# Attention scores as pairs of heads on two 64-row halves of the TensorE array

## The diff under test

Four heads become two pairs. Head pair p has one head on rows 0 to 48 and the other on rows 64 to 112 of the array: 48 rows of scores (the product of the two low parts is left out, and K's two parts are stored in swapped order) and one row for the maximum. The two matmuls of a pair write to different PSUM banks. A mask takes two steps on each half, 128 and 64 columns wide, from 64-row halves of the identity, of a copy with its halves exchanged, and of the masks. A reduction never spans a seam of 512 columns within a head any more: query blocks over 512 keys are reduced in two parts, joined by one small maximum. There are 20 units of maxima in place of 22, and 20 pairs of exponential units (40 exponentials) in place of 38. The program order is a fixed string.

```diff
-    KR = 4 * HD
+    NT = 2
+    NP = QH // NT
+    RT = P // NT
+    KR = 3 * HD
...
     for qb in range(NB):
-        w = (qb + 1) * P
-        n = QH if w <= BANK // 2 else 2 if w <= BANK else 1
-        units1 += [(j, j + n, qb, w) for j in range(0, QH, n)]
+        for k0 in range(0, (qb + 1) * P, BANK):
+            w = min(BANK, (qb + 1) * P - k0)
+            n = min(BANK // w, NP)
+            units1 += [(p, p + n, qb, k0, w) for p in range(0, NP, n)]
...
+                for t in range(NT):
+                    heads = slice((g * QH + t * NP) * HD, (g * QH + (t + 1) * NP) * HD)
+                    for dst, src, hi in ((Q[i], q_scr, 0), (K[i], k_scr, 1)):
+                        sp.dma_start(dst[RT * t:RT * t + 2 * HD, :, cols],
+                                     src[heads, :, toks].rearrange("(p d) a t -> (d a) p t", p=NP)).then_inc(qk_in[i][f], 16)
+                        sp.dma_start(dst[RT * t + 2 * HD:RT * t + KR, :, cols],
+                                     src[heads, hi, toks].rearrange("(p d) t -> d p t", p=NP)).then_inc(qk_in[i][f], 16)
...
+            def select(t, half):
+                return (identb if t == half else identx)[tile(t), :]
...
-                for j in range(j0, j1):
-                    o = s1[u % 2][:, (j - j0) * L // (j1 - j0):]
-                    for k0 in range(0, w, BANK):
-                        k1 = min(k0 + BANK, w)
-                        nc.tensor.matmul(o[:, k0:k1], Q[i][:, j, qb * P:(qb + 1) * P], K[i][:, j, k0:k1],
-                                         start=True, stop=k1 < w)
-                    mm = nc.tensor.matmul(o[:, w - P:w], identb[:, :], mask_q[:, :], start=False, stop=True)
+                for p in range(p0, p1):
+                    o = [s1[u % 2][:, t * BANK + (p - p0) * w:t * BANK + (p - p0 + 1) * w] for t in range(NT)]
+                    diag = k0 + w == (qb + 1) * P
+                    for t in range(NT):
+                        rows = slice(RT * t, RT * t + KR)
+                        mm = nc.tensor.matmul(o[t], Q[i][rows, p, qb * P:(qb + 1) * P], K[i][rows, p, k0:k0 + w],
+                                              start=True, stop=not diag)
+                    if diag:
+                        for t in range(NT):
+                            nc.tensor.matmul(o[t][:, w - P:w], select(t, 0), mask_q[tile(t), :], start=False, stop=False)
+                        for t in range(NT):
+                            mm = nc.tensor.matmul(o[t][:, w - RT:w], select(t, 1), mask_q[tile(t), 0:RT],
+                                                  start=False, stop=True)
...
-                for j in range(j0, j1):
-                    o = s2[u % NS2][:, (j - j0) * w:(j - j0 + 1) * w]
-                    mm = nc.tensor.matmul(o, K[i][:, j, kb * P:(kb + 1) * P], Q[i][:, j, f * BANK + lo:(f + 1) * BANK],
-                                          start=True, stop=not diag)
+                wait(pe, e2_ok, N2 * n + before2[v] + 1)
+                for p in range(p0, p1):
+                    o = [s2[(NT * v + t) % NS2][:, (p - p0) * w:(p - p0 + 1) * w] for t in range(NT)]
+                    for t in range(NT):
+                        rows = slice(RT * t, RT * t + KR + 1)
+                        mm = nc.tensor.matmul(o[t], K[i][rows, p, kb * P:(kb + 1) * P],
+                                              Q[i][rows, p, f * BANK + lo:(f + 1) * BANK], start=True, stop=not diag)
                     if diag:
-                        mm = nc.tensor.matmul(o[:, 0:P], identb[:, :], mask_k[:, :], start=False, stop=True)
+                        for t in range(NT):
+                            nc.tensor.matmul(o[t][:, 0:RT], select(t, 0), mask_k[tile(t), RT:P], start=False, stop=False)
+                        for t in range(NT):
+                            mm = nc.tensor.matmul(o[t][:, 0:P], select(t, 1), mask_k[tile(t), :], start=False, stop=True)
...
             def maxima_end(n, h, i):
+                dve.wait_ge(r1_ok, (N1 + 1) * n + N1)
+                nc.vector.tensor_tensor(mx[:, :, HALF:NB], mx[:, :, HALF:NB], mx2[:, :, :], ALU.max).then_inc(mx_ok, 1)
...
+TENSOR_ORDER = "mmrmrsmrsmmssrsmrsmmsrrmsrsmmsrsmmsrsmmsrsmmsrmsmsrsmrs"
```

More of the change, by code:

```diff
@@ L324, in _ @@
                     wait(act, qk_st[u % NST], 16 * (v // NST))
-                    nc.scalar.activation(qk_h[:, u % NST, 0, :], pmm[u % 4][:, :], ACT.Identity, bias=bias,
+                    nc.scalar.activation(qk_h[:, u % NST, u // KB, :], pmm[u % 4][:, :], ACT.Identity, bias=bias,
                                          scale=QS / (XS * WS)).then_inc(qkf_ok, 1)
@@ L393, in _ @@
                     dve.wait_ge(qkf_ok, v + 1)
-                    nc.vector.tensor_tensor(qk_h[:, u % NST, 1, :], qk_f[:, u % 2, :], qk_h[:, u % NST, 0, :], ALU.subtract
+                    nc.vector.tensor_tensor(qk_h[:, u % NST, 1 - u // KB, :], qk_f[:, u % 2, :], qk_h[:, u % NST, u // KB, :],
+                                            ALU.subtract
                                             ).then_inc(qkl_ok, 1)
@@ L475, in phase_attend @@
     for qb in range(NB):
-        w = (qb + 1) * P
-        n = QH if w <= BANK // 2 else 2 if w <= BANK else 1
-        units1 += [(j, j + n, qb, w) for j in range(0, QH, n)]
+        for k0 in range(0, (qb + 1) * P, BANK):
+            w = min(BANK, (qb + 1) * P - k0)
+            n = min(BANK // w, NP)
+            units1 += [(p, p + n, qb, k0, w) for p in range(0, NP, n)]
     N1 = len(units1)
     groups = [(f, kb, max(kb * P - f * BANK, 0)) for f in range(2) for kb in range((f + 1) * BANK // P)]
-    units2 = []
+    pairs2 = []
     for g, (f, kb, lo) in enumerate(groups):
[L484 to L487, removed]
+        n = min(BANK // (BANK - lo), NP)
+        pairs2 += [(p, p + n, g) for p in range(0, NP, n)]
+    N2, NG = NT * len(pairs2), len(groups)
+    end2 = [sum(g <= b for _p0, _p1, g in pairs2) for b in range(NG)]
     end_av = [sum(f <= b for f, _kb, _lo in groups) for b in range(2)]
@@ L490, in phase_attend @@
     NS2, NPR = 3, 4
-    before2 = [u - NS2 if u >= NS2 else max(v for v in range(N2) if v % NS2 == u) - N2 for u in range(N2)]
+    used2 = [max(u for u in range(N2) if u % NS2 == r) - N2 for r in range(NS2)]
+    before2 = [max(u - NS2 if u >= NS2 else used2[u] for u in (NT * v, NT * v + 1)) for v in range(len(pairs2))]
     assert N1 % 2 == 0 and NG % NPR == 0
@@ L496, in phase_attend @@
         sem = lambda n: ctx.enter_context(nc.semaphore(n))
-        Q = [sb(f"Q{i}", [KR + 1, QH, L], F16) for i in range(2)]
-        K = [sb(f"K{i}", [KR + 1, QH, L], F16) for i in range(2)]
+        Q = [sb(f"Q{i}", [P, NP, L], F16) for i in range(2)]
+        K = [sb(f"K{i}", [P, NP, L], F16) for i in range(2)]
         V = [sb(f"V{i}", [P, NB, QR], F32) for i in range(2)]
@@ L503, in phase_attend @@
         mx = sb("mx", [P, QH, NB], F32)
+        mx2 = sb("mx2", [P, QH, HALF], F32)
         mxT = sb("mxT", [QH * NB, P], F16)
-        zrow = sb("zrow", [QH, BANK], F16)
-        onerow = sb("onerow", [QH, BANK], F16)
+        onerow = sb("onerow", [NP, L], F16)
         oT = sb("oT", [P, 2, BANK], F32)
@@ L510, in phase_attend @@
         identb = sb("identb", [P, P], BF16)
+        identx = sb("identx", [P, P], BF16)
         mask_q = sb("mask_q", [P, P], BF16)
@@ L528, in phase_attend @@
         cst = sem("cst")
+        cst2 = sem("cst2")
+        mx_ok = sem("mx_ok")
         qk_in = [[sem(f"qk_in{i}_{f}") for f in range(2)] for i in range(2)]
         v_in = [sem(f"v_in{i}") for i in range(2)]
-        zr_ok = sem("zr_ok")
         one_in = [sem(f"one_in{i}") for i in range(2)]
@@ L571, in phase_attend @@
         block = ctx.enter_context(nc.Block())
-        QK_DMAS = 16 * 7
-        order = attend_order(units1, units2, groups, before2, P, QH, BANK, NPR)
+        QK_DMAS = 16 * 4 * NT
+        order = attend_order(N1, len(pairs2), NG, end_av)
         @block.sync
@@ L579, in load_qk @@
                 b, g, h, i = n // GPB, n % GPB, n // 2, n % 2
-                wait(sp, s2_ok, N2 * (n - 2) + end2[NG - 1 if f else HALF + HALF - 1] if h else 0)
+                wait(sp, s2_ok, len(pairs2) * (n - 2) + end2[NG - 1 if f else NB - 1] if h else 0)
                 cols = slice(f * BANK, (f + 1) * BANK)
[L582 to L596, removed]
+                toks = slice(b * L + f * BANK, b * L + (f + 1) * BANK)
+                for t in range(NT):
[5 more added lines that the diff above has]
+                                     src[heads, hi, toks].rearrange("(p d) t -> d p t", p=NP)).then_inc(qk_in[i][f], 16)
+                if n < 2 and f == 0:
+                    sp.wait_ge(cst, 4)
+                    for t in range(NT):
+                        r = RT * t + KR
+                        sp.dma_start(K[i][r:r + 1, :, :], onerow[:, :]).then_inc(one_in[i], 16)
             def load_v(n):
@@ L605, in maxima_row @@
                 sp.wait_ge(r1_ok, (N1 + 1) * (n + 1))
```

(148 more changed lines are left out.)

## The program it belongs to

```python
# attention: B = 2, L = 1024, D = 512, 32 heads of 16
q = (x @ Wq.T + bq).reshape(b, l, h, hd).transpose(0, 2, 1, 3)   # k and v alike
scores = jnp.einsum('bhqd,bhkd->bhqk', q, k) / math.sqrt(hd)
scores = jnp.where(causal, scores, -jnp.inf)
att = jax.nn.softmax(scores, axis=-1)
out = jnp.einsum('bhqk,bhkd->bhqd', att, v)
return out @ Wo.T + bo
# whole program
x = x + attn(layernorm(x))
x = x + ffn(layernorm(x))            # weights dequantised from int32
x = x + topk_gated_mlp(layernorm(x)) # the k smallest |silu| zeroed
x = x + ffn(layernorm(x))
```

## Where the time went without the edit

| | before |
|---|---|
| median of 3 runs | 2089.05 us (2088.74 to 2104.59) |
| the profiled execution | 2088.99 us, span 2087.0 us |
| granted TensorE clock over the span | 0.977 |
| TensorE busy, 300 to 400 us | 100.00 us, clock 1.00 |
| VectorE busy, 300 to 400 us | 75.34 us |
| ScalarE busy, 300 to 400 us | 65.76 us |
| GpSimd busy, 300 to 400 us | 52.02 us |
| TensorE busy, 160 to 200 us | 29.32 us, clock 0.50 |

### Profiler output for the unedited kernel

One profiled execution on the slowest core, in us unless ns is written; L12 is line 12 of the kernel. 1 busy time (PEld: TensorE's weight loads), 2 busy tenths in 40 slices (PEclk: granted clock), 3 DMA queues, 4 the chain that ended last, 5 costly groups with the idle time before them and its releaser, 6 DMA issues. The chain is left out here.

```text
span 2087.0 us, 38577 instructions
## 1 busy us (share of the span) xinstructions
PE 1981.2 (95%) x14288; PEld 1237.8 (59%) x14288; DVE 1489.7 (71%) x2440; ACT 1030.7 (49%) x1949; POOL 624.5 (30%) x792
## 2 busy tenths in 40 slices
PE   7997999999999878999999999999999999999989
PEld 3443444444444346777677677675775766757756
DVE  6536777777775231598789889897888889888941
ACT  4321666666667311464564563554645636535511
POOL 4685353555464321012113112120112111111221
PEclk9995999999999889999999999999999999999999
DMA  7764445435443550301302103105030030131000
GB/s 240 220 193 115 116 101 144 112 104 152 115 133 88 178 199 1 109 1 43 121 30 80 56 17 113 55 1 183 2 129 22 35 119 1 55 119 55 11 11 11
DMA packets 129802, 187.38 MB, mean 90 GB/s; under 512 B 44768, under 2 KB 85872, under 8 KB 129664
## 3 DMA queue, kind: packets, MB, share of 16 engines
q1 hardware_dynamic: 122576, 167.37, 26.4%
q0 software_dynamic: 4064, 12.65, 1.9%
q10 hardware_dynamic: 3024, 5.51, 0.7%
HBM read 151.59 MB, written 33.62 MB: 89 GB/s over the span
## 5 line engine op out<-in xcount | busy, mean ns | idle before, releaser
L1344 POOL TENSOR_TENSOR lohi<-h,lohi 128x256 f16<-128x256 f32 x224 | 174.1, 777 | 872.3 <-ACT lohi L1496 872.1
L848 DVE TENSOR_REDUCE mx<-s 128x1 f32<-128x640 f32 (+6 forms) x352 | 352.0, 1028 | 105.2 <-PE s L734 104.6
L1485 ACT ACTIVATE kept<-ax,T 128x1376 f16<-128x1376 f32 x248 | 356.9, 1439 | 122.3 <-DVE T L1559 116.4
L1553 DVE TENSOR_SCALAR_CACHE_REDUCE junk<-ax,T 128x1376 f16<-128x1376 f32 x248 | 406.4, 1639 | 2.7
L827 ACT ACTIVATE pr<-s 128x512 f32<-128x512 f32 (+1 forms) x608 | 309.6, 580 | 164.6 <-PE s L756 108.4
L1382 PE MATMUL ga<-xT_f,w_gate 128*128 128x256 f16 x2688 | 332.8, 274 | 7.6 <-DVE h L1610 4.6
L1392 PE MATMUL acc<-w_down,lohi 128*128 128x512 f16 x1344 | 326.2, 379 | 9.0 <-POOL lohi L1344 8.9
L1382 PE MATMUL ub<-xT_f,w_up 128*128 128x256 f16 x2688 | 331.9, 274 | 0.0
L1382 PEld LDWEIGHTS ga<-xT_f,w_gate 128*128 128x128 f16 x2688 | 263.3, 98 | 79.7 <-DVE h L1610 7.2
L1382 PEld LDWEIGHTS ub<-xT_f,w_up 128*128 128x128 f16 x2688 | 264.0, 98 | 31.4
L732 PE MATMUL s<-K,Q 65*128 65x512 f16 (+3 forms) x768 | 202.4, 342 | 15.3 <-DMA K<-onerow 12.7
(11 more groups left out here) (140 smaller groups left out, 2396.4 us busy)
## 6 DMA issues: line engine op xcount, KB each, us to landing
ring<-wgu_scr SPq DMA_DIRECT2D x64, 688.0 KB, 5.3
ring<-wd_scr SPq DMA_DIRECT2D x24, 768.0 KB, 4.7
wgu_scr<-tk_h POOLq DMA_DIRECT2D x32, 172.0 KB, 2.6
q_scr<-qk_h SPq DMA_DIRECT2D x16, 256.0 KB, 2.9
k_scr<-qk_h SPq DMA_DIRECT2D x16, 256.0 KB, 4.7
v_scr<-v_f SPq DMA_DIRECT2D x16, 256.0 KB, 4.4
Q<-q_scr SPq DMA_DIRECT2D x32, 128.0 KB
K<-k_scr SPq DMA_DIRECT2D x32, 128.0 KB
```

Source lines behind the costliest of these rows:

```text
L848: nc.vector.tensor_reduce(mx[:, j0:j1, qb], scores, AX.X, ALU.max).then_inc(r1_ok, 1)
L1344: nc.gpsimd.tensor_tensor(hT[j % 2][:, 1, :], h[j % 2][:, :], hT[j % 2][:, 0, :], ALU.subtract).then_inc(hl_ok, 1)
L1485: nc.scalar.activation(kept[0][:, :], ax[k % 2][:, 1, :], ACT.Sign, scale=-1.0, bias=TF[:, 1:2], accum_out=cnt[:, 1:2]).then_inc(c1_ok, 1)
L1553: nc.vector.tensor_scalar(junk[:, :], ax[k % 2][:, 0, :], TF[:, 0:1], -float(KZERO), ALU.is_lt, ALU.add, accum_out=cnt[:, 0:1]).then_inc(c ...
```

## Forecast, written ahead of the run

VectorE was to become the limit of attention: 23.5 us busy plus 2.5 us idle make 26.0 us per group in place of 31.16. Over 16 groups that saves 83 us, giving 2006 us, range 1978 to 2040.

## On the chip

Run time went down by 3.0%.

The changed kernel takes 2035.83 us (median of 4 runs, 2031.22 to 2039.37). In its comparison the kernel before took 2096.82 us (median of 4); the ratio of the two is 0.9704, with a 95% interval of 0.9642 to 0.9766. The medians differ by 61.0 us. The profiled executions lie closer together, 2087.0 and 2036.4 us of span: of the runs of before, some take about 2090 us and some about 2105, and the profiled one (2088.99 us) is among the first, while that of the changed kernel (2038.18 us) is the second slowest of its four.

A forecast was written before the change was run, and what follows sets the result against it.

The forecast's parts named there:

- TensorE as the limit before: Attention stage before the change: TensorE is busy without a gap from 200 to 600 us, 31.16 us per group of four heads.
- simultaneous streaming as the source of the gain: Score matmuls in attention: if both row halves stream at the same time, scores fall from 15.8 to 7.9 us per group.
- So VectorE becomes the limit: Attention groups after the change: VectorE, busy 23.5 us per group, sets the pace, against TensorE's 23.3 and ScalarE's 21.
- The period of a group: Attention, one group of four heads: 26.0 us after the change in place of 31.16.
- 2.5 us of idle time: VectorE in each attention group: waits on transposes of the maxima and on score buffers add 2.5 us, giving 26.0.
- The masks: Mask matmuls on TensorE in attention: they keep about 3.8 us per group, with fewer columns but more instructions.
- The products: Four heads' products on TensorE in attention: about 1.07 us per 512 columns, nine times per group, 9.6 us.
- The saving was counted for 16 groups: Attention stage: 16 groups each go from 31.16 to 26.0 us, 83 us less in all.
- The way to the other side: Attention scores: halves don't stream together, scores stay at 15.8 us per group, time about 2113 us; slower by over 1%: 0.09.
- The forecast's reason: Masks in attention, if halves don't stream together: twice as many mask instructions add some 1.5 us per group.
- Forecast saving: Whole kernel: 83 us less, all from attention groups, with all other stages untouched; faster by over 1%: 0.86.

## Looking back

### Why the prediction was right in direction and roughly in size, and wrong in what limits the kernel

The main cause of the measured outcome, 2035.8 us against 2096.8 (ratio 0.9704, 0.9642 to 0.9766), is that the score matmuls of two heads, on 64-row halves of the array, stream at the same time: two of 512 columns take 0.22 us together, what one took before. With the two heads' score matmuls put on the same rows of the array, so that they run one after the other (with single masks as before), and the units and order of the change kept, the kernel took 2120.9 us, 85 us more, and the groups of four heads 32.07 us in place of 26.8. The new units and program order bring nothing while the scores are serial: that kernel is 1.2% slower than the one before. What they add once the halves stream isn't shown.

Point by point, of 2006 us that were forecast (1978 to 2040) and 2035.8 measured:

- TensorE as the limit before, and simultaneous streaming as the source of the gain: right. Its scores were to fall by 7.9 us per group; counted with the waits and tiling changes among them they fell by 6.2 (16.3 to 10.1).
- "So VectorE becomes the limit": this step failed. With each reduction halved, VectorE's busy time fell from 85 to 53 us per 100, and the kernel took 2035.6 us, no less. With each exponential halved it took 2024.9 us, with both halved 2017.4. The shortest group went from 26.45 us to 26.39, 25.71 and 24.80 in these three. What sets the group in its place is TensorE's in-order list: 21.5 us of instructions at the measured distances, and about 5 us of waits and tiling changes between them, of which some 1.7 go when both other engines have half the work. No engine's throughput alone is the limit. About 1.2 of the rest are tiling changes; that the remainder is the handing over of too few score buffers is argued, as no run had more of them.
- The period of a group was forecast at 26.0 us; an ordinary one takes 26.8. The size was nearly right by luck: 2.5 us of idle time were added to VectorE's 23.5, where about 5 belonged to TensorE's 21.5 (which itself had been put at 23.3).
- The masks were taken to cost the same 3.8 us as before. Four of a pair take 0.09 us, so they cost 2.9; with the waits and tiling changes behind them it is 6.1, against 4.5 before, so nothing was gained there.
- The products were priced at 1.07 us for 512 columns, which is how long such a row of the trace lasts; from its start to the next it is 1.00. Over a group it hardly matters: 9.6 us forecast, 9.4 before and 9.3 after.
- Left out altogether: TensorE's wait for the row of maxima, which a DMA brings. Before, TensorE had enough other work to cover that transfer in all 14 groups. After, three of 14 groups wait 1.9 to 2.3 us for it, the granted clock falls from 2.4 to 1.2 GHz for 6.8 us, and those groups take 31 us again; a fourth waits 1.5 us at full clock and takes 28. Together they cost 13.8 us above ordinary groups. With the row sent to a tile that nobody reads and the wait taken away, the kernel took 2020.4 us, 15.4 less, and no group was above 26.9.
- The saving was counted for 16 groups; 14 have maxima of another group beside them. The 14 saved 46.8 us, the first maxima with the slot behind them 5.3, and the last stretch cost 2.8 more. In it ScalarE is busy 23.3 of 30 us, there are no maxima left to interleave, and the granted clock was at 1.2 GHz for 3.4 us (from 617.5), which it wasn't before; how much each of these costs isn't shown.
- The way to the other side, halves that don't stream together, was put at 2113 us; with the matmuls on the same rows, where they can't, the kernel took 2120.9. The forecast's reason, 1.5 us per group for twice as many mask instructions, was not part of that run, which had single masks; its groups took 0.9 us more than before.

Forecast saving 83 us; 61.0 between the medians, 50.6 in the profiled executions. The difference of 32 us to the latter: 13.8 for the long groups; 11.5 for ordinary groups of 26.82 in place of 26.0 (14 x 0.82); and 6.5 for two groups too many (10.3), less what the ends and the stages outside attention gave (3.8).

### What to carry to other kernels

Where TensorE sets the pace and two independent products have few contraction rows (48 and 49 here, of the 64 that a half has), try them on the two row halves, each with its own PSUM bank: here they took half the time on the array. When one engine is relieved by a quarter, the next limit need not be the next busiest engine: with an in-order list and two or three buffers, waits and tiling changes came to 5 us of 26.8 here. Only a run that halves an engine's work shows whether it counts, and one that halves two at once shows what they hide of each other. Look for transfers that the removed work had covered: one that TensorE now waits for by 2 us can cost 4 us, as the clock falls behind it.

### What was not expected of the hardware

- In the changed kernel a gap of 1.92 to 2.28 us on TensorE was followed by 1.2 GHz, each time beginning 1.2 to 1.8 us after work had resumed and lasting 6.8 us (both read from the mean clock of the windows), while TensorE was busy most of the time. A gap of 1.50 us (work resumed at 225.88) was not. The length of the gap alone doesn't decide. With the reductions halved, the clock fell behind gaps of 1.77 us (224.08) and 1.75 us; with reductions and exponentials both halved, it stayed behind one of 1.82 us. The first two rows show the 1.75 us and a window behind it, the other two the 1.82 us and a window around it:

```profile
281.54 0.39 PE L783 MATMUL s<-Q,K 49*128 49x512 f16 x2 [1.75 <-DMA Q<-mxT]
284.00:285.00 1.00, 1.00 (x12) 0.46 (x8) 1.00 (x2) 0.49 (x2) 0.00 (x0) 0.50 0.72 164
```

```profile
252.15 0.39 PE L783 MATMUL s<-Q,K 49*128 49x512 f16 x2 [1.82 <-DMA Q<-mxT]
252.00:262.00 10.00, 9.16 (x134) 4.63 (x136) 5.20 (x10) 5.43 (x18) 5.33 (x8) 1.00 0.70 177
```

- In its last group the changed kernel's clock fell at 617.5 us for 3.4 us, behind waits of 0.45 us for the row and 0.69 and 0.59 us for exponentials. Why it fell there stays open.
- Four mask matmuls on two halves (two of 64 columns, two of 128) take 0.09 us from the first start to that of the next instruction, less than the 0.12 us of two 128-row masks of 128 columns.
- A change from scores to products on column strips holds TensorE for 0.09 us, on row halves as on full rows; the way back doesn't. Between row halves and transposes on the whole array, about 0.09 us are lost each way.
